# Local attention: which work of the next tiles ScalarE and VectorE take first

## The edit

On ScalarE the exponentials of an even tile and the mask of the odd tile after it move from the even tile's own turn to the end of the odd tile before, ahead of the copy of the projection. The odd tiles' exponentials and the even tiles' masks stay. In tile 0 the copy of the last piece of v (copy_qkv 5) goes ahead of the first copy of the heads. On VectorE the rotated addition of tile 0's turn, and the second addition of the feed-forward in tile 3's, go ahead of the maximum and subtraction (softmax_shift). Nothing is added or taken away but the two instructions' first instance, which goes ahead of the first body.

```diff
--- before.py
+++ after.py
@@ -862,7 +862,8 @@
                 for tt in range(TILES):
                     ahead = not (final and tt + 1 >= TILES)
                     further = not (final and tt + 3 >= TILES)
-                    exps(g, tt)
+                    if tt % 2 == 1:
+                        exps(g, tt)
                     if ahead:
                         copy_turned(g, tt + 1, 0)
                     if further:
@@ -880,6 +881,7 @@
                     if ahead:
                         copy_turned(g, tt + 1, 2)
                         copy_turned(g, tt + 1, 3)
+                    if ahead and tt % 2 == 1:
                         write_mask(g, tt + 1)
                     if further:
                         copy_qkv(g, tt + 3, 3, PROJECTION_BANK[tt][3], True)
@@ -904,13 +906,16 @@
                         rnorm(g, tt + 3)
                     if feed and tt == 1:
                         copy_gate(g, 2, 1)
-                    copy_heads(g, tt, 0)
                     if further and tt == 0:
                         copy_qkv(g, tt + 3, 5, PROJECTION_BANK[tt][5], True)
+                    copy_heads(g, tt, 0)
                     copy_heads(g, tt, 1)
                     if further and tt > 0:
                         copy_qkv(g, tt + 3, 5, PROJECTION_BANK[tt][5], True)
                     if tt % 2 == 1:
+                        if ahead:
+                            exps(g, tt + 1)
+                            write_mask(g, tt + 2)
                         copy_projected(g, tt // 2)
                     if reload and tt == 0:
                         load_projection(l, 2)
@@ -926,6 +931,8 @@
                     for c in range(4):
                         copy_turned(first, 0, c)
                 rnorm(first, tt)
+            exps(first, 0)
+            write_mask(first, 1)
             body(0, 0, False, False)
             for l in range(0, DEPTH - 1):
                 for b in range(1, BODIES):
@@ -1031,13 +1038,15 @@
                         add_down(g, b, 0, 1)
                     if further:
                         norms(g, tt + 3)
+                    if feed and tt == 3:
+                        add_down(g, b, 1, 1)
+                    if nearer and tt == 0:
+                        add_rotated(g, tt + 2)
                     if ahead:
                         softmax_shift(g, tt + 1)
-                    if feed and tt == 3:
-                        add_down(g, b, 1, 1)
                     if feed and tt == 2:
                         gated(g, 0, 1)
-                    if nearer:
+                    if nearer and tt > 0:
                         add_rotated(g, tt + 2)
                     if feed and tt == 2:
                         gated(g, 1, 1)
```

## The program it belongs to

```python
def attn_layer(x, Wqkv, qs, ksc, Wo):           # 16 heads of 64
    q, k, v = (sh(t) for t in jnp.split(x @ Wqkv, 3, -1))
    q = l2norm(q) * qs
    k = l2norm(k) * ksc
    q = q * cos * scale + rotate_half(q) * sin * scale
    k = k * cos * inv + rotate_half(k) * sin * inv
    out = local_attention(q, k, v)              # windows of 32, each sees itself and the one before
    return out.transpose(0, 2, 1, 3).reshape(b, n, INNER) @ Wo

def ffn_layer(x, g, bln, W1, b1, W2, b2):
    xn = (x - mu) / jnp.sqrt(var + 1e-05) * g + bln
    a, gate = jnp.split(xn @ W1 + b1, 2, -1)
    return a * jax.nn.gelu(gate, approximate=False) @ W2 + b2

for i in range(6):
    x = attn_layer(shift_tokens(x), Wqkv[i], q_scale[i], k_scale[i], Wo[i]) + x
    x = ffn_layer(shift_tokens(x), ln_g[i], ln_b[i], W1[i], b1[i], W2[i], b2[i]) + x
```

## Where the time went without the edit

| | before |
|---|---|
| median of 3 runs (lowest, highest) | 5736.77 us (5723.56, 5736.94) |
| profiled execution: its own time, span in the trace | 5720.09 us, 5717.0 us |
| PE busy | 4567.5 us, 80% of the span |
| PEld busy | 2793.7 us, 49% |
| DVE busy | 4160.6 us, 73% |
| ACT busy | 4225.4 us, 74% |
| POOL busy | 2652.0 us, 46% |
| mean granted TensorE clock | 0.889 |

### Profiler output for the unedited kernel

One profiled execution on the slowest core, in us unless ns is written; L12 is line 12 of the kernel. 1 busy time (PEld: TensorE's weight loads), 2 busy tenths in 40 slices (PEclk: granted clock), 3 DMA queues, 4 the chain that ended last, 5 costly groups with the idle time before them and its releaser, 6 DMA issues. The chain is left out here.

```text
span 5717.0 us, 161595 instructions
## 1 busy us (share of the span) xinstructions
PE 4567.5 (80%) x67664; PEld 2793.7 (49%) x67664; DVE 4160.6 (73%) x6571; ACT 4225.4 (74%) x8543; POOL 2652.0 (46%) x1155
## 2 busy tenths in 40 slices
PE   1000599999999999886666699999999999959888
PEld 0000366666666666532222366666666666625554
DVE  6889677777777777666556577777777777756766
ACT  4664477877777777648888677777787777738878
POOL 0000466666666666313443566566666666500430
PEclk6555799999999999977667799999999999979999
DMA  1000222222222222100000122222222222200000
GB/s 55 1 1 0 65 57 69 60 72 62 71 60 70 60 72 61 43 14 1 0 0 0 36 59 67 62 67 65 68 66 68 63 68 63 57 10 1 4 4 8
DMA packets 181291, 247.76 MB, mean 43 GB/s; under 512 B 52077, under 2 KB 80233, under 8 KB 180073
## 3 DMA queue, kind: packets, MB, share of 16 engines
q1 hardware_dynamic: 176264, 221.95, 15.6%
q10 hardware_dynamic: 4320, 15.73, 1.0%
HBM read 43.50 MB, written 5.24 MB: 9 GB/s over the span
## 5 line engine op out<-in xcount | busy, mean ns | idle before, releaser
L402 PE MATMUL PS<-arena 128*128 128x512 f32 x2304 | 1205.2, 620 | 58.3 <-DVE arena L1018 24.5
L1094 POOL TENSOR_TENSOR lns<-arena 128x1024 f32<-128x1024 f32 x192 | 542.2, 2824 | 831.0 <-DVE arena L980 440.9
L1094 POOL TENSOR_TENSOR arena<-arena 128x1024 f32<-128x1024 f32 x192 | 630.1, 3282 | 472.2 <-DVE arena L980 472.2
L969 DVE TENSOR_REDUCE arena<-arena 128x32 f32<-128x2048 f32 x192 | 438.9, 2286 | 462.6 <-ACT arena L769 462.6
L1097 POOL TENSOR_TENSOR lnc<-arena 128x1024 f32<-128x1024 f32 x192 | 548.9, 2859 | 0.0
L2489 POOL TENSOR_TENSOR arena<-arena 128x1024 f32<-128x1024 f32 x128 | 297.1, 2356 | 467.3 <-ACT arena L2320 467.3
L464 PEld LDWEIGHTS PS<-arena 64*64 64x64 f32 x24576 | 393.5, 135 | 238.4 <-issue 235.2
L402 PEld LDWEIGHTS PS<-arena 128*128 128x128 f32 x2304 | 367.6, 191 | 286.3 <-issue 93.6
L768 ACT ACTIVATE arena<-PS 128x512 f32<-128x512 f32 x768 | 479.8, 625 | 20.4 <-PE PS L402 10.2
L769 ACT ACTIVATE arena<-PS 128x512 f32<-128x512 f32 x768 | 484.6, 631 | 0.0
L1097 POOL TENSOR_TENSOR arena<-arena 128x1024 f32<-128x1024 f32 x192 | 479.7, 2499 | 0.0
(11 more groups left out here) (277 smaller groups left out, 10784.6 us busy)
## 6 DMA issues: line engine op xcount, KB each, us to landing
arena<-arena SPq DMA_DIRECT2D x2880, 64.0 KB, 2.0
arena<-in_L_ffn_Wqkv ACTq DMA_DIRECT2D x30, 512.0 KB, 4.1
arena<-in_L_ffn_Wo SPq DMA_DIRECT2D x48, 128.0 KB, 2.9
scratch<-arena SPq DMA_DIRECT2D x4, 1024.0 KB, 4.7
arena<-scratch SPq DMA_DIRECT2D x4, 1024.0 KB, 7.8
arena<-in_L_ffn_W SPq DMA_DIRECT2D x12, 341.0 KB, 3.2
arena<-in_L_ffn_Wqkv SPq DMA_DIRECT2D x6, 512.0 KB, 4.9
arena<-in_ffn_scales SPq DMA_DIRECT2D x12, 128.0 KB, 3.3
```

The source lines that it names most:

```text
L402: pe.matmul(PS[:, QKV + bank, :], xs[uu % 2][:, par * P:(par + 1) * P], w, start=True, stop=True).then_inc(qkv_ready, 1)
L969: dve.tensor_reduce(nrm[:, 3, :], h3(sq), AX_X, ALU.add).then_inc(norm2_own, 1)
L1094: pool.tensor_tensor(halves(heads(t2)), halves(heads(raws[par]))[:, :, ::-1, :], sine, ALU.mult)\
```

## On the chip

Faster: a run takes 1.7% less time than it did.

| | before | after |
|---|---|---|
| median of 4 runs (lowest, highest) | 5733.0 us (5723.56, 5736.94) | 5632.33 us (5632.09, 5636.01) |
| ratio to before, 95% interval | | 0.9828 (0.9811 to 0.9845) |
| span of the profiled execution | 5717.0 us | 5634.1 us |

The ratio makes 98.6 us of 5733.0. The forecast was 5683 us, between 5640 and 5716: the direction was right, the size was a little over half of what came.

A forecast was written before the change was run, and what follows sets the result against it. TensorE was taken to bound the attention bodies, so only its waits counted: 38 us from two waits on ScalarE plus 16 us from two on VectorE, 54 us off 5736.77, gave 5683 us, between 5640 and 5716.

The forecast's parts named there:

- only TensorE's waits: Attention bodies: TensorE is nearly always at work, one body taking about 73.5 us, so only its waits can be won.
- list of waits: TensorE's recurring waits per attention body: mask 0.36 us, ScalarE's copy 0.46, gated product 0.75, normalised input 0.30.
- exponentials and mask fit into the 2.87 us: ScalarE before the copy of the projection: exponentials (about 0.95 us) and mask (1.04 us) fit its idle time, delaying nothing.
- The forecast's way to a slower kernel: ScalarE, waiting for a later subtraction, delays the projection's copy 0.4 us in 96 units: near 5770 us; slower had chance 0.05.
- ScalarE then runs 1 us ahead: Every even tile: ScalarE runs about 1 us ahead after the projection's copy, 2 us ahead after the mask's old place.
- the wait of the transposes for ScalarE's copy: TensorE's transposes wait 0.46 us a body for ScalarE's copy of earlier ones; counted as won in full.
- its own wait: TensorE's scores wait 0.36 us a body for the mask; counted as won in full.
- a third of the waits for the normalised input and the gated product: TensorE's two waits on VectorE: earlier copies and the two additions win a third of 1.05 us x 46, 16 us.
- the four waits counted: TensorE's waits for mask, ScalarE's copy, gated product and normalised input: 1.87 us a body, 86 us over 46 bodies.

## Review

### Why the prediction was wrong

The prediction held that in the attention layers only TensorE's waits can be won, counted four of them from a list of waits, and came to 54 us. It was a forecast of faster, and faster it was, but 98.6 us were won and the time fell below the range.

The main cause of the measured outcome is the place of the mask. With the masks alone moved the kernel took 5675.48 us against 5719.14, by the ratio 44.6 us of the 98.6. Some 25 us more are the second addition's and 15 to 23 us the earlier copy of v's; the exponentials moved alone gave nothing, and no run shows a gain of the first addition.

- That only TensorE's waits count: right in the main. The two calls of the block, from the first copy of the projection to the last, took 95.2 us less in the profiled execution; TensorE's idle time there fell by 81 us, and its busy time by 14 us with the same instructions at the same granted clock of 1.00.
- That exponentials and mask fit into the 2.87 us in which ScalarE waits for the projection, without delaying its copy: right. 0.99 us of the 2.87 us is left. The forecast's way to a slower kernel, in which ScalarE holds that copy back by 0.4 us in each of 96 units, was not seen; it would also have made about 5775 us, not 5770.
- That ScalarE then runs 1 us ahead from the exponentials on, and that the wait of the transposes for ScalarE's copy (0.46 us a body) is won in full: wrong. With the exponentials alone moved the kernel took 5729.06 us against 5726.62. ScalarE waited 0.78 us for the first piece of the projection to q, k, v instead, which TensorE only begins after its transposes, and from there was no earlier than before. The copy that the transposes wait for lies right behind that piece, and of the wait's 27.6 us 24.8 are still there after the change.
- That moving the mask wins its own wait, 0.36 us a body or 17 us, and a third of the waits for the normalised input and the gated product at most: far too small, and this is the mis-sized term that weighs most. The wait itself was sized well: 17.8 us before, 0.7 after. But in its old place the mask also held up each copy that ScalarE had behind it, and through VectorE's sum of squares and what follows it the normalised input and the gated product. With the masks alone moved, counted from the copy of the projection, the copy behind the mask started 0.78 us earlier, the last step of the normalised input 0.75 us and the first gated product 0.97 us. TensorE's wait for the normalised input was gone (12.4 us before) and its wait for the gated product fell from 27.8 to 11.4 us. That an instruction behind the mask can't go first is also a rule of the Trainium skill (Perfetto Trace Analysis, Tensor Engine Instruction): ScalarE and VectorE are called strict first-in-first-out there. The trace agrees: the copy behind the mask started 8.62 us after the copy of the projection while the mask stood ahead of it, and 7.84 us after it once the mask was gone from there.
- The list of waits: a fifth was left out, and so put at nothing. The projection to q, k, v waited for the second addition of the feed-forward, 24.5 us in the page of before, and with that addition alone moved the kernel won 24.6 us. The list had been taken from 3200 to 4200 us, where a call begins, and there that wait shows 5 times in about 13 bodies; in the whole trace it shows 33 times. Even in that stretch it stood above the 3.0 us of the normalised input, which was counted:

```profile
PE PS L402 <- DVE arena L1018: 3.6, 5, 0.7
```

- The copy of the last piece of v in tile 0: not priced by itself. Without the exponentials and masks moved it shows no gain that can be told: with the second addition moved the kernel took 0.9957 of before, with the first addition and the copy of v moved as well 0.9952. With all the rest of the change in place, leaving it out makes 5647.60 us instead of 5632.33, 15.3 us more, or 23.1 us by the ratios to before (0.9868 and 0.9828). TensorE's wait for the normalised input had covered a second one in the same tile, for the copy of its transposes; once the first is gone the second shows (4.7 us before, 13.7 with the masks alone moved, 14.9 with all but the copy of v, 3.8 after the whole change).

So the four waits counted, 86 us by the forecast's own reckoning, were no upper bound for this change: with one of them hardly touched the gain was 98.6. With the fifth, the five waits have 110.1 us in the page of before (17.8 + 27.6 + 27.8 + 12.4 + 24.5).

What stays open: whether the first addition helps where the copy of v is in place wasn't tried alone. And the profiled spans differ by 82.9 us, not 98.6: the two attention blocks took 95 us less, the rest of the program, where next to nothing was changed (the first tiles of each call), 12 us more in the profiled execution of after. That rest took 2312.0 us before and 2324.3 after; in the profiled executions of the other six runs, it took from 2313.5 to 2323.2 us, so nearly as much of a difference comes without a change. Why is not known.

### What to carry to other kernels

On an engine that works in order, price an instruction by what stands behind it up to the next wait for somebody else, not by the wait that names it: the mask, 0.36 us of named wait a body, was worth 44.6 us, and the exponentials, as long on the engine (1.05 us and 1.04), nothing, since a wait for TensorE came right behind them. Read waits from settled turns of a loop, or from the whole page, since the first turns can have other ones. And a reordering that shows no gain may win once another has cleared the wait in front of it, so try it again on top: in the median of all bodies the pair of tiles 0 and 1 took 35.94 us instead of 35.96 when the copy of v, with the first addition, was moved on top of the second addition, and 35.19 instead of 35.74 when it was moved on top of all the rest.

### What the runs showed of the hardware

The first bodies of a call aren't like the later ones: with the second addition alone moved, the pairs of tiles 2 and 3 of the first call took 36.7 to 37.1 us six times and 36.0 to 36.2 us from then on until the last body. The first of the six has no feed-forward woven in; the other five have the same instructions as the later ones, but for the loads of a layer's weights in every fourth body. What makes the difference wasn't looked for.

TensorE's shown idle time carries most of the gain but not all. Ahead of the projection to q, k, v, the scores, the second transposes (two groups) and the value matmuls it fell by 75.1 us (58.3 + 30.8 + 22.9 + 4.7 + 28.4 = 145.1, and 21.0 + 9.1 + 21.0 + 3.8 + 15.1 = 70.0), of 95 us in the attention blocks. The Trainium skill (Perfetto Trace Analysis, Tensor Engine Instruction) says that the profiler works out the end of a matmul and doesn't observe it. If so, a part of a wait can look like work, which no run here shows directly. The trace agrees as far as it goes: TensorE's busy time in the attention blocks fell by 14 us, and in the two pairs of tiles by 0.34 us (69.91 to 69.57), with the same instructions.
